# Two shared steps of layer 0 cut into pieces inside the stage of decay ratios, and the low parts of the mixed rows on VectorE

## The chip, the cores and the metric

The kernel runs on one core of one Trainium2 chip. The metric is device time in microseconds, from launch to end, and lower is better. The core has five instruction streams that run side by side and meet through semaphores: PE (TensorE), DVE (VectorE), ACT (ScalarE), POOL (GpSimd) and SP (SyncE, which here only issues DMAs).

## The reference

The program is four layers in a row over `x` of 4 x 512 x 512 (batch, time, channel). Every layer mixes the rows by a two-sided decaying sum along time, with the same side input as key and value in all layers and the running `x` as gate, and puts a feed-forward part behind it. Cut to what the change touches (layer 0; layer 1 has another router and more matrices, layers 2 and 3 are quantised):

```python
def mix(r, k, v, w, u, time_emb):                 # r = x, k = v = fside
    decay = exp(-exp(w)) * (0.5 + 0.5 * tf)       # one number per batch and channel
    ek, ekv = exp(min(k, 30)), exp(min(k, 30)) * v
    nf, df = scan(a = a * decay + ekv), scan(b = b * decay + ek)        # forward in time
    nb, db = the same scans backward in time
    euk = exp(min(u + k, 30))
    num, den = nf + nb - ekv + euk * v, df + db - ek + euk
    return sigmoid(r) * num / max(den, 1e-8) * (0.8 + 0.2 * tf)

z = mix(x, fside, fside, w, u, cond)
x = x + (shared(z) + sum over the 4 best of 16 experts of w_e * expert_e(z)) / 5
shared(z) = (silu(z @ ws1) * (z @ ws3)) @ ws2     # hidden width 1024
```

Layer 3 multiplies by weights that are rounded to a small block format (blocks of 32 share an exponent). The rounding depends on the weights alone, so it can be done at any time before layer 3; there are 48 row tiles of 128 x 512 of them.

## The kernel before, in words

`x` lives transposed in SBUF (`XT`: channel on the partition, time along the row), in 4 channel groups by 4 batches, 16 pieces of 128 x 512. There is no scheduler: each engine's function (`block.vector`, `block.scalar`, `block.gpsimd`, `block.tensor`, `block.sync`) is the written-out order of its instructions, and the `s_...` semaphores count what is done.

**The stage of decay ratios** is a loop over i = 0 to 15 (batch i // 4, channel group i % 4), one pass for each piece. PE turns the natural rows of the side input (`turn_side`), of `x` (`turn_x`) and of the mixed rows (`turn_z`) with transposes (L2083). ACT takes the turned side rows out of PSUM as `ek` (exponential) and `kt` (`begin`, L1676 and L1677), makes `euk` (`diagonal`, L1697 and L1699), takes `XT` out (L1731), makes the sigmoid `sg` (L1735), the high part `Zh` of the mixed rows (L1711) and their natural copy `zrs` (L1714), and the first guess of 1/den by a logarithm and an exponential (`guess`, L1703 to L1707). DVE does the four scans (L1204, L1206, L1224), the sums (L1212, L1230, L1247 for `den`), two steps that refine the guess (L1252, L1253), the ratio `ro` (L1255) and the product with the sigmoid (`z_mul`, L1283). POOL makes the low part `Zl` = sg - Zh (`z_lo`, L1949). In pass i, DVE finishes the ratio of i - 1; ACT's `diagonal` waits for that ratio because it overwrites `euk`. SP stores `kt`, `ek`, `ekv` (L967 to L969) and `zrs` (L955), loads the next batches (`load_side` L946, `load_x` L950), and in pass 2 zeroes three buffers in memory (L975, L977).

**The shared steps of layer 0** are 16 steps n: weight portion u = n // 4 (256 of the 1024 hidden columns), batch tt = n % 4. A step is 48 matmuls of 128 x 512 for the hidden rows (L2126: two halves m of 24, each product done as three passes high-high, high-low, low-high), a silu on ACT (L1752), the gate product on DVE (`gate`, L1318), high part on ACT (L1756) and low part on POOL (L1986), and 24 matmuls for the outputs (L2140), which DVE adds to `XT` (`add_out`, L1324, four additions). The outputs of step n - 1 are issued behind the hidden rows of step n. Between its gates DVE rounds weight tiles of layer 3 (`mx_tile`, ten instructions L1339 to L1349, table `MX_STEPS` says how many per step). SP loads the weight portions (`shared_part`, L938; POOL splits them, L1954) and the tiles' rows (`wt`, `wt_b`), and stores the rounded rows (`wo`). Step 8 begins with the router.

**The base stage of layer 1** (32 steps s, about 1290 to 1712 us) multiplies with the base matrices (L2308, 128 groups of 12 matmuls). DVE gates them in pairs (`base_pair`, L1592 and L1598), makes one ternary weight tile of layer 2 per step (`ternary`, L1354 to L1357), parts of the last decay ratios, and in the steps of `MX_BASE` one rounded tile, all with the single row buffer `wt`.

## Time and profile before

| | |
|---|---|
| median of 3 runs (lowest, highest) | 2181.74 us (2177.96, 2183.05) |
| the profiled execution's own time | 2179.97 us |
| its span, first to last instruction | 2178.3 us |
| busy share of the span | PE 80%, DVE 76%, ACT 52%, POOL 29% |
| mean granted clock of TensorE | 0.91 |
| stage of decay ratios, from the program's start to PE's first shared matmul | 228.57 us |
| from there to the router's first matmul (shared steps 0 to 7) | 133.27 us |

A row of the timeline gives start, duration, engine, source line, operation, and output and inputs by the program's names; the bracket is the time for which the engine had been idle just before, and what ended that. A row marked x4 merges four in a row.
### The profile page before, as it was taken

To read this page: it belongs to the slowest core of one execution; us is meant where nothing else is said; L and a number is where in the kernel's file an instruction comes from. 1 tells how busy PE (TensorE), PEld (TensorE's weight loads), DVE (VectorE), ACT (ScalarE), POOL (GpSimd) and SP (SyncE) were. 2 spreads that over 40 slices of the span, in tenths; PEclk is the share of its full clock that TensorE was granted. 3 is DMA by queue.
4 is the path that set the end of the run, shared out by engine and by line. 5 is a ranking of instruction groups with operands and counts; after the bars stand their busy time and mean duration, and the time that the engine had idled before them with its cause. 6 is when DMAs were issued, how large, how long until landed. Compare 5 with 4: busy or idle time off the path is not lost.

```text
span 2178.3 us, 26185 instructions
## 1 busy us (share of the span) xinstructions
PE 1748.2 (80%) x7299; PEld 1158.9 (53%) x7332; DVE 1657.8 (76%) x2800; ACT 1124.9 (52%) x1756; POOL 626.1 (29%) x447
## 2 busy tenths in 40 slices
PE   2221899977999999999687989889888858888885
PEld 1111677765444444444575767777666734444442
DVE  6799697687789899989455546766767748988885
ACT  7788212210667777777432114344231278888871
POOL 0111222376345444444531201001010013333332
PEclk6555899998999999999898989999999979999998
DMA  5643221023798877782801011221242642222112
GB/s 159 246 145 96 86 66 56 25 31 62 220 264 238 239 186 194 189 243 54 299 31 37 1 46 61 87 78 60 89 122 70 139 101 44 53 52 60 48 39 44
DMA packets 245755, 237.47 MB, mean 109 GB/s; under 512 B 98143, under 2 KB 173550, under 8 KB 245504
## 3 DMA queue, kind: packets, MB, share of 16 engines
q1 hardware_dynamic: 225616, 202.28, 31.2%
q0 software_dynamic: 20016, 33.73, 7.9%
q8 instruction: 55, 0.90, 0.2%
q14 instruction: 68, 0.56, 0.1%
HBM read 250.82 MB, written 73.73 MB: 149 GB/s over the span
## 4 chain that ended last, share of the span: by engine, by line
PE 34%; DVE 30%; issue 11%; DMA 10%; ACT 9%; SPq 3%; POOL 3%; DVEq 0%; ACTq 0%; POOLq 0%
PE bank L2235 10%; PE bank L2126 5%; PE bank L2250 4%; DMA zg<-zrow,slot_token 2%; DMA wt<-in_L_ffn_w_dram 2%; PE bank L867 2%; PE bank L2140 2%; PE bank L886 1%; DVE i L702 1%; PE bank L2231 1%; DVE XT L1324 1%; DMA wt<-in_L_ffn_w_down_dram 1%; DVE nf L1204 1%; DVE wv L1343 1%; PE bank L2162 1%
## 5 line engine op out<-in xcount | busy, mean ns | idle before, releaser
L2235 PE MATMUL bank<-ring_all,zTs 128*128 x640 | 289.6, 595 | 5.6 <-issue 3.9
L2030 POOL DMA_INDIRECT acc<-oe,slot_token x80 | 138.7, 1733 | 236.6 <-ACT oe L1810 228.9
L2235 PEld LDWEIGHTS bank<-ring_all,zTs 128*128 128x128 f32 x640 | 115.4, 190 | 124.9 <-issue 124.8
L2250 PE MATMUL bank<-ring_all,hTs 128*128 x320 | 151.3, 595 | 2.8 <-DVE hTs L1507 2.6
L2308 PE MATMUL bank<-W0h,Zh 128*128 128x512 f32 x256 | 106.6, 416 | 20.4 <-DVE sg L1592 10.0
L2308 PE MATMUL bank<-W1h,Zh 128*128 128x512 f32 x256 | 104.3, 407 | 22.5 <-DVE cwb L1592 13.2
L2083 PE MATMUL bank<-ident,sg 128*128 128x128 f32 x64 | 17.7, 432 | 117.8 <-DVE sg L1283 117.7
L2308 PE MATMUL bank<-W0h,Zl 128*128 128x512 f32 x256 | 105.0, 410 | 0.0
L2308 PE MATMUL bank<-W0l,Zh 128*128 128x512 f32 x256 | 104.7, 409 | 0.0
L2308 PE MATMUL bank<-W1h,Zl 128*128 128x512 f32 x256 | 102.9, 402 | 0.0
L2308 PE MATMUL bank<-W1l,Zh 128*128 128x512 f32 x256 | 102.5, 401 | 0.0
L1954 POOL TENSOR_TENSOR W0l<-raw,W0h 128x1024 fp32r<-128x1024 f32 x18 | 45.0, 2502 | 200.1 <-ACT W0h L1665 191.6
L2023 POOL DMA_INDIRECT zg<-zrow,slot_token x80 | 90.4, 1130 | 31.6 <-issue 22.8
L1954 POOL TENSOR_TENSOR W1l<-raw,W1h 128x1024 fp32r<-128x1024 f32 x17 | 41.3, 2427 | 189.1 <-ACT W1h L1665 189.1
L1752 ACT ACTIVATE sg<-bank 128x512 f32<-128x512 f32 x48 | 28.4, 591 | 112.6 <-PE bank L2126 80.7
L2126 PE MATMUL bank<-Zh,W0h 128*128 128x512 f32 x192 | 77.4, 403 | 10.3 <-DVE sg L1318 4.9
L2126 PE MATMUL bank<-Zh,W1h 128*128 128x512 f32 x192 | 77.5, 403 | 8.8 <-DVE prb L1395 4.6
L1324 DVE TENSOR_TENSOR XT<-XT,bank 128x512 f32<-128x512 f32 x96 | 61.5, 682 | 28.2 <-PE bank L2140 28.1
L2083 PE MATMUL bank<-ident,nat 128*128 128x128 f32 x128 | 31.2, 417 | 63.9 <-DMA nat<-in_x_dram 45.9
L1949 POOL TENSOR_TENSOR Zl<-sg,Zh 128x512 fp32r<-128x512 f32 x16 | 22.8, 1426 | 193.5 <-ACT Zh L1711 193.5
L2250 PEld LDWEIGHTS bank<-ring_all,hTs 128*128 128x128 f32 x320 | 54.5, 190 | 43.1 <-issue 43.0
L2083 PEld LDWEIGHTS bank<-ident,sg 128*128 128x128 f32 x64 | 11.8, 218 | 123.4 <-DVE sg L1283 123.4
(402 smaller groups left out, 5247.5 us busy)
## 6 DMA issues: line engine op xcount, KB each, us to landing
ring_all<-in_L_ffn_we_dram SPq DMA_DIRECT2D x240, 512.0 KB
wt<-in_L_ffn_w_dram SPq DMA_DIRECT2D x64, 256.0 KB, 3.1
ratios<-ro SPq DMA_DIRECT2D x48, 256.0 KB, 2.4
acc<-zero SPq DMA_DIRECT2D x2, 4096.0 KB, 18.6
back<-acc SPq DMA_DIRECT2D x32, 256.0 KB
r<-ratios SPq DMA_DIRECT2D x32, 256.0 KB, 3.3
raw<-in_L_ffn_ws_dram SPq DMA_DIRECT2D x24, 256.0 KB, 3.5
ek<-fek SPq DMA_DIRECT2D x18, 256.0 KB, 3.5
```

Of the source, the lines that this page charges most:

```text
L867: mm = pe.matmul(bo[:, :], ibT[:, q, :], dT[:, q, :], start=(q == 0), stop=(q == F // P - 1))
L1324: v.tensor_tensor(xt, xt, obk[d][:, :], ALU.add).then_inc(s_x, 1)
L1752: a.activation(sg[m][:, :], hbk[m][0][:, :], ACT.Silu).then_inc(s_silu, 1)
L1954: g.tensor_tensor(W[par][1][:, rows:rows + 2, :], raw[q % 2][:, :, :], W[par][0][:, rows:rows + 2, :].bitcast(F32), ALU.subtract).then_inc ...
L2023: g.indirect_dma_start(out=zg[t % NG][:, :], out_offset=None, in_=zrow, in_offset=bass.IndirectOffsetOnAxis(ap=slot_token[:, t:t + 1], axi ...
L2030: g.indirect_dma_start(out=accs[t % 2], out_offset=bass.IndirectOffsetOnAxis(ap=slot_token[:, t:t + 1], axis=0), in_=oe[t % 3][:, :], in_o ...
L2083: mm = pe.transpose(dst[:, q * P:(q + 1) * P], src(q), ident[:, :])
L2126: last = pe.matmul(hbk[m][k][:, :], W[par][w][:, c, k * HU + m * P:k * HU + (m + 1) * P], Z[act][:, c, tt * S:(tt + 1) * S], start=(c == 0 ...
L2140: mm = pe.matmul(obk[d][:, :], W[par][w][:, 4 + m, d * P:(d + 1) * P], G[g_par][act][:, m, :], start=(m == 0 and (w, act) == PASSES[0]), s ...
L2235: mm = pe.matmul(hbk[1][t % 2][:, :], zTs[t % 2][:, c, :], weights(c), start=(c == 0), stop=(c == C - 1))
L2250: mm = pe.matmul(obk[1 + t % 2][:, :], hTs[t % 2][:, m, :], weights(C + m), start=(m == 0), stop=(m == 1))
L2308: mm = pe.matmul(quad[i % 4][:, :], Z[act][:, c, ti * P:(ti + 1) * P], W[par][w][:, c, :], start=(c == 0 and (w, act) == PASSES[0]), stop= ...
```

## The change

Steps 0 and 1 (weight portion 0, batches 0 and 1) leave the stage of shared steps. Their pieces stand in the passes of the decay-ratio loop: 24 matmuls of hidden rows at the end of PE's passes 5 and 6 (step 0) and 10 and 11 (step 1), and 24 of outputs at the end of passes 9 and 14; a silu on ACT in passes 6, 7, 11, 12, a high part in 7, 8, 12, 13, the gate on DVE in 7, 8, 12, 13, the four additions in 10 and 15, the low parts on POOL. They have buffers of their own (`sg0`, in the place of `wt` and `wv`). To free PSUM banks, the side input is turned two passes ahead instead of four, in two banks instead of four, and `turn_x` and `turn_z` have one bank each instead of two. The side rows of batch b + 1 are loaded in pass 4b + 2 instead of at the end of batch b - 1. The low parts of the mixed rows move from POOL to DVE (`z_low(i - 2)` in pass i). Steps 0 and 1 had three weight tiles between them; these move to steps 3, 9 and 15 of the base stage. The weight portion parts 5, 6 and 7 are asked for one step earlier, as seen from the steps that are left.

```diff
+EARLY = 2
-    MX_STEPS = {n: 2 for n in list(range(1, 8)) + [12, 13, 14, 15] + [18, 19]}
-    MX_STEPS.update({0: 1, 8: 1, 9: 1, 10: 1, 11: 1, 17: 1})
-    MX_BASE = [k for k in range(32) if k % 3 == 2 or k >= 24]
+    MX_STEPS = {n: 2 for n in list(range(EARLY, 8)) + [12, 13, 14, 15] + [18, 19]}
+    MX_STEPS.update({8: 1, 9: 1, 10: 1, 11: 1, 17: 1})
+    MX_BASE = [k for k in range(32) if k % 3 == 2 or k >= 24 or k in (3, 9, 15)]
...
     # SP, stage of decay ratios
                 if i:
                     store_z(i - 1)
+                if c == 2 and b + 1 < NB:
+                    load_side(b + 1)
...
-            if b + 2 < NB:
-                load_side(b + 2)
-            if b == 1:
+            if b == 0:
                 shared_part(2)
...
     # SP, shared steps
+        sp.wait_ge(s_gl, 2 * EARLY)
         mx_load(0)
-        for n in range(N0):
+        shared_part(5)
+        for n in range(EARLY, N0):
...
-            if tt < 3 and q < 3 * U1:
+            if n >= 4 and tt < 3 and q < 3 * U1:
                 shared_part(q)
+            elif n in (2, 3):
+                shared_part(n + 4)
...
     # DVE
+        def z_low(i):
+            v.wait_ge(s_zh, i + 1)
+            v.tensor_tensor(Z[1][:, c, part], sg[i % 2][:, :], Z[0][:, c, part].bitcast(F32), ALU.subtract).then_inc(s_z, 1)
+        def early_gate(n, m):
+            v.wait_ge(s_silu, 2 * n + m + 1)
+            v.scalar_tensor_tensor(sg0[m][:, :], sg0[m][:, :], 1.0 / (K0 + 1.0), hbk[m][1][:, :], ALU.mult, ALU.mult).then_inc(s_g, 1)
+        def early_add(n):
+            for d in range(C):
+                v.wait_ge(s_o, 4 * n + d + 1)
+                v.tensor_tensor(xt, xt, quad[d][:, :], ALU.add).then_inc(s_x, 1)
...
             lay_forward(v, 0, i, eks[c % 2], ekvs[c % 2], 1)
+            if i >= 2:
+                z_low(i - 2)
             if i:
                 ratio_dve(v, i - 1, i - 1, euk, inv0, ro[:, :])
                 z_mul(i - 1, (c + 1) % 2, ro[:, :])
+            n = (i - 5) // 5
+            if 0 <= n < EARLY and i - 5 * n in (7, 8):
+                early_gate(n, i - 5 * n - 7)
+            if i in (10, 15):
+                early_add(i // 5 - 2)
             lay_backward(v, i, 0, i, 0)
...
     # ACT
+        def early_silu(n, m):
+            a.wait_ge(s_h, 2 * n + m + 1)
+            a.activation(sg0[m][:, :], hbk[m][0][:, :], ACT.Silu).then_inc(s_silu, 1)
+        def early_hi(n, m):
+            a.wait_ge(s_g, 2 * n + m + 1)
+            a.activation(G[n % 2][0][:, m, :], sg0[m][:, :], ACT.Copy).then_inc(s_gh, 1)
...
-            if i == (NB - 1) * C - 1:
+            if i == 2 * C - 1:
                 split_hi(2, 1, 0, 0, 4, [])
+            n = (i - 5) // 5
+            if 0 <= n < EARLY and i - 5 * n in (6, 7):
+                early_silu(n, i - 5 * n - 6)
+            if 0 <= n < EARLY and i - 5 * n in (7, 8):
+                early_hi(n, i - 5 * n - 7)
...
     # POOL
         for i in range(NB * C):
-            if i:
-                z_lo(i - 1)
...
+            if 0 <= n < EARLY and i - 5 * n in (7, 8):
+                early_lo(n, i - 5 * n - 7)
+        for r in range(EARLY):
+            split_lo(3 + r, 1, 2 * r)
+        for n in range(EARLY, N0):
...
     # PE
-        for i in range(C):
+        for i in range(2):
             turn_side(i)
         for i in range(NB * C):
             turn_x(i)
             if i:
                 turn_z(i - 1)
-            if i + C < NB * C:
-                turn_side(i + C)
+            if i + 2 < NB * C:
+                turn_side(i + 2)
+            n = (i - 5) // 5
+            if 0 <= n < EARLY and i - 5 * n in (5, 6):
+                early_hidden(n, i - 5 * n - 5)
+            if 0 <= n < EARLY and i - 5 * n == 9:
+                early_outputs(n)
...
-        for n in range(N0):
+        pe.wait_ge(s_x, 4 * EARLY)
+        for n in range(EARLY, N0):
```

What PE has to do in passes 6 and 7, before (`nat_75` holds the side rows, `nat_76` the rows of `x`, `sg_...` the mixed rows):

```order
L2083 MATMUL bank<-ident,sg_79 128x128 x4
L2083 MATMUL bank<-ident,nat_75 128x128 x4
L2083 MATMUL bank<-ident,nat_76 128x128 x4
L2083 MATMUL bank<-ident,sg_78 128x128 x4
L2083 MATMUL bank<-ident,nat_75 128x128 x4
```

And after, the end of pass 6 (its turn of the side rows, then the first and the last of 24 matmuls) and the start of pass 7:

```order
L2140 MATMUL bank<-ident,nat_75 128x128 [waits s_fev,s_nat0]
L2140 MATMUL bank<-ident,nat_75 128x128 x3
L2171 MATMUL bank<-Zh,W0h 128x512 [waits s_z,s_wlo,s_whi]
...
L2171 MATMUL bank<-Zh,W0l 128x512
L2140 MATMUL bank<-ident,nat_76 128x128 [waits s_xev,s_nat1]
L2140 MATMUL bank<-ident,nat_76 128x128 x3
L2140 MATMUL bank<-ident,sg_78 128x128 [waits s_zev,s_zm]
```

The turn of `x` that pass 7 needs now stands behind the 24 matmuls, and these behind the turn of side rows, which waits for their load (`s_nat0`).

SP at the start of the shared steps, before (`raw_70`, `raw_69`: weight portion parts; `wt`, `wt_b`: rows of the tiles):

```order
L999 DMA wt<-in_L_ffn_w_gate_dram 128x512 [waits s_zst0,s_ini]
L999 DMA wt_b<-in_L_ffn_w_gate_dram 128x512
L938 DMA raw_70<-in_L_ffn_ws_dram 128x512 [waits s_wlo]
L938 DMA raw_70<-in_L_ffn_ws_dram 128x512
L999 DMA wt<-in_L_ffn_w_gate_dram 128x512 [waits s_wd]
L1005 DMA wq_gate<-wo 128x512 [waits s_wq]
```

And after:

```order
L1001 DMA wt<-in_L_ffn_w_gate_dram 128x512 [waits s_gl,s_zst0,s_ini]
L941 DMA raw_70<-in_L_ffn_ws_dram 128x512 [waits s_wlo]
L941 DMA raw_70<-in_L_ffn_ws_dram 128x512
L1001 DMA wt_b<-in_L_ffn_w_gate_dram 128x512
L1001 DMA wt<-in_L_ffn_w_gate_dram 128x512 [waits s_wd]
L1007 DMA wq_gate<-wo 128x512 [waits s_wq]
```

The load of a weight portion part, which waits for POOL's split of an earlier part (`s_wlo`), moves ahead of the second row load, and no such load stands between the first tile and its store.

## Rows read from the trace of the kernel before

**Rows 1.** Windows: the stages (columns as described above)
```profile
31.00:226.00 195.00, 38.85 (x160) 31.65 (x160) 170.61 (x192) 157.12 (x224) 30.28 (x18) 0.51 0.45 154
226.00:362.00 136.00, 129.52 (x557) 105.98 (x558) 114.46 (x197) 26.54 (x41) 36.32 (x32) 0.97 0.24 76
```
**Rows 2.** Timeline: one pass of the decay-ratio loop
```profile
189.93 0.75 DVE L1255 SCALAR_TENSOR_TENSOR ro<-num,nncb,inv 128x512 f32<-128x512 f32 x1
...
193.12 0.60 ACT L1731 ACTIVATE XT<-bank 128x512 f32<-128x512 f32 x1
193.26 0.69 DVE L1289 SCALAR_TENSOR_TENSOR ekv<-ek,kt 128x512 f32<-128x512 f32 x1 [0.66 <-ACT kt L1677]
193.81 1.28 ACT L1735 ACT_TABLE_LOAD   x1
...
195.11 0.63 ACT L1735 ACTIVATE sg<-XT 128x512 f32<-128x512 f32 x1
195.64 0.61 ACT L1711 ACTIVATE Zh<-sg 128x512 fp32r<-128x512 f32 x1
...
196.33 1.46 POOL L1949 TENSOR_TENSOR Zl<-sg,Zh 128x512 fp32r<-128x512 f32 x1 [10.74 <-ACT Zh L1711]
196.58 1.75 DVE L1247 TENSOR_TENSOR euk<-euk,df 128x512 f32<-128x512 f32 x1
...
198.37 0.72 ACT L1703 ACTIVATE inv<-euk,edge 128x512 f32<-128x512 f32 x1 [0.33 <-DVE euk L1247]
...
202.12 0.75 DVE L1255 SCALAR_TENSOR_TENSOR ro<-num,nncb,inv 128x512 f32<-128x512 f32 x1
```
**Rows 3.** Timeline: L1247 of pass 0, in which POOL does nothing
```profile
25.63 0.68 DVE L1247 TENSOR_TENSOR euk<-euk,df 128x512 f32<-128x512 f32 x1
```
**Rows 4.** Timeline: a load of 1 MB, and PE's wait for it
```profile
170.83 0.51 SPq L950 DMA_DIRECT2D nat<-in_x_dram  x1
...
178.04 1.12 PE L2083 MATMUL bank<-ident,nat 128*128 128x128 f32 x4 [10.96 <-DMA nat<-in_x_dram]
```
**Rows 5.** Windows: the granted clock at the first shared matmuls
```profile
230.00:232.00 2.00, 2.00 (x6) 1.63 (x5) 0.00 (x0) 0.00 (x0) 0.00 (x0) 0.50 0.89 253
...
234.00:236.00 2.00, 2.00 (x11) 1.62 (x10) 1.19 (x4) 0.00 (x0) 0.00 (x0) 1.00 0.27 104
```
**Rows 6.** Timeline of PE: first shared matmuls, at either clock
```profile
228.57 0.77 PE L2126 MATMUL bank<-Zh,W0h 128*128 128x512 f32 x1 [0.84 <-POOL Zl L1949]
...
233.40 0.43 PE L2126 MATMUL bank<-Zh,W0l 128*128 128x512 f32 x1
```
**Rows 7.** Timeline of DVE: tiles and gates of steps 0 to 7
```profile
234.71 0.69 DVE L1339 TENSOR_REDUCE am<-wt 128x16 f32<-128x512 f32 x1 [8.15 <-DMA wt<-in_L_ffn_w_gate_dram]
...
239.84 0.68 DVE L1318 SCALAR_TENSOR_TENSOR sg<-sg,bank 128x512 f32<-128x512 f32 x1
...
245.78 2.54 DVE L1343 TENSOR_TENSOR wv<-wt_b,iv 128x512 f32<-128x512 f32 x1
...
263.44 0.68 DVE L1339 TENSOR_REDUCE am<-wt_b 128x16 f32<-128x512 f32 x1
...
271.11 0.69 DVE L1349 SCALAR_TENSOR_TENSOR wo<-wv,sc 128x512 bf16<-128x512 f32 x1 [1.94 <-DMA wq_gate<-wo]
...
290.09 0.69 DVE L1349 SCALAR_TENSOR_TENSOR wo<-wv,sc 128x512 bf16<-128x512 f32 x1 [1.79 <-DMA wq_gate<-wo]
...
361.02 0.68 DVE L1318 SCALAR_TENSOR_TENSOR sg<-sg,bank 128x512 f32<-128x512 f32 x1
```
**Rows 8.** Timeline: the base stage, behind step 3, in 5 and 6, behind 9
```profile
1345.64 0.87 DVE L1592 SCALAR_TENSOR_TENSOR sg<-sg,ck,bank 128x256 f32<-128x256 f32 x2 [5.28 <-ACT sg L1898]
...
1372.10 0.69 DVE L1349 SCALAR_TENSOR_TENSOR wo<-wv,sc 128x512 bf16<-128x512 f32 x1
...
1375.93 0.49 DVE L1354 TENSOR_SCALAR wt<-wt,wscale 128x512 f32<-128x512 f32 x1 [1.63 <-DMA wt<-in_L_ffn_w_dram]
...
1427.23 0.87 DVE L1592 SCALAR_TENSOR_TENSOR sg<-sg,ck,bank 128x256 f32<-128x256 f32 x2 [6.23 <-ACT sg L1898]
```

More of the change, by code:

```diff
@@ L122, in adaln_ffn_kernel @@
     G = [[sb(f"G{u}{p}", [P, 2, S], F32R) for p in "hl"] for u in range(2)]
-    nat = [sb(f"nat{u}", [P, Q, D], F32, at=g_at + u * Q * D * 4) for u in range(2)]
+    nat = [sb(f"nat{u}", [P, Q, D], F32, at=w1_at + 4 * S * 4 + u * Q * D * 4) for u in range(2)]
+    sg_at = g_at + 4 * 2 * S * 4
     Ssum = sb("Ssum", [P, T // P, HU], F32, at=g_at)
@@ L135, in adaln_ffn_kernel @@
     wv = sb("wv", [P, D], F32)
+    sg0 = [sb(f"sg0{m}", [P, S], F32, at=sg_at + 2 * S * 4 + CW_SLOTS * S * 4 + m * D * 4) for m in range(2)]
     wo = sb("wo", [P, D], BF16)
@@ L505, in out_buf @@
     def out_buf(k):
[L506 removed]
+        return wo_b if k % 2 and mx_before(4) < k < mx_before(N0) else wo
     def row_buf(k):
@@ L1478, in _ @@
         sh = 1.0 / (K0 + 1.0)
-        for n in range(N0 // 2):
-            shared_step(n, sh, n == 0, lambda k: k, we)
+        v.wait_ge(s_gl, 2 * EARLY)
+        for n in range(EARLY, N0 // 2):
+            shared_step(n, sh, n == EARLY, lambda k: k, we)
             if n == 2:
@@ L1993, in scatter_slots @@
                                          in_=pay[b][:, q, k, :], in_offset=None, bounds_check=E0 * T - 1, oob_is_err=False).then_inc(s_sct, 16)
-        for n in range(N0):
+        for r in range(EARLY):
+            split_lo(3 + r, 1, 2 * r)
+        for n in range(EARLY, N0):
             u, tt = divmod(n, 4)
@@ L2212, in _ @@
         pe.wait_ge(s_zev, NB * C)
-        for n in range(N0):
+        pe.wait_ge(s_x, 4 * EARLY)
+        for n in range(EARLY, N0):
             if n == N0 // 2:
                 router(0, n)
-            step(n, C * (n + 1) if n < 4 else None, n > 0, None, count_chosen if n >= N0 // 2 else None)
+            step(n, C * (n + 1) if n < 4 else None, n > EARLY, None, count_chosen if n >= N0 // 2 else None)
         pe.wait_ge(s_row, 16)
```

64 lines of the change are left out of this document (49 added, 15 removed).

## The prediction

> **What bounds the kernel now.** I read the windows by stage first. In the stage of decay ratios PE is busy 38.85 of 195 us at a granted clock of 0.51, while DVE has 170.61 and ACT 157.12; in the shared steps 0 to 7 PE is busy 129.52 of 136 us [rows 1]. The change moves 144 matmuls (two steps of 72) from the second place to the first. So the question is not what 144 matmuls cost PE, but what two engines that are nearly full pay for taking in their helpers, and whether PE is really what ends last in the shared steps. For that I read the timelines.
>
> One pass of the decay-ratio loop lasts 12.19 us from ratio to ratio (189.93 to 202.12) [rows 2]. DVE idles in it only 0.66 us, for ACT's `kt`. ACT has about as little: in front of its guess at 198.37 it idled 0.33 us, because `den` (L1247) comes then [rows 2]. And L1247 lasts 1.75 us beside POOL's `Zl`, where it lasts 0.68 us in pass 0, in which POOL does nothing [rows 2, 3].
>
> In the shared steps the reader is to see DVE's rows: in steps 1 to 7 DVE never waits for PE, only for the store of a rounded tile (1.94 and 1.79 us) [rows 7]; its last gate of step 7 starts at 361.02 and the router follows. DVE, not PE, sets the end there. What the change is worth there is what it takes from DVE.
>
> **The shared steps.** DVE's first tile starts at 234.71, its first tile of step 2 at 263.44: steps 0 and 1 take 28.7 us of its time [rows 7], with three tiles and four gates and four additions. That goes. Corrections, in order:
> - Step 2 has no additions of step 1 any more: four at 0.6 us, -2.4.
> - The waits for stores: SP was held by a weight portion part that waits for POOL's split, and sent the tile's store after it. In the new order no such load stands between tile and store in steps 2 and 3. What I expect late next there is nothing: the next tile's write comes 4.5 us after the last tile ended, and a store that is sent at once has landed by then, as in steps 4 to 7, where there is no such wait. So 1.94 + 1.79 go, -3.7. At worst they stay.
> - POOL now splits two portion parts while DVE's first tile runs. Beside one such split L1343 took 2.54 us instead of 0.69 [rows 7], so two cost about 3.7, and low parts that the additions covered cost 0.7 more: +4.4.
> Sum: -28.7 - 2.4 - 3.7 + 4.4 = -30.4. PE's own floor from 228.57: 408 matmuls at 0.228 us ((129.52 - 4.83) / (557 - 11)) [rows 1, 6] and 2.3 for the cold start are 95.4 us, and a few waits for the first gates; DVE's path is 132 - 30 = 102 us, so DVE still ends last, by some 4 us. Bounds: -25 (store waits stay and the splits cost double) to -33.
>
> **The passes of the ratio loop.** Low parts on DVE: L1247 gets back 1.06 (1.75 - 0.68), an addition-like row of 0.61 start to start is added, so 12.19 - 0.45 = 11.74 us a pass. ACT's limit is then 0.05 below: the 0.33 of waiting for `den` is all it had. Ten passes (5 to 14) gain 4.5 us; in passes 2 to 4 the wait for loads behind the zeroing takes the gain, and 1 us comes from the 1 MB side load that no longer competes there. -5.5.
>
> Pieces on ACT: a silu needs its table and itself, as the sigmoid does: 1.30 + 0.53 = 1.83 us start to start (193.81, 195.11, 195.64) [rows 2]; four are 7.3. Four high parts at 0.54 are 2.2. ACT has 0.05 us of slack, so +9.3. The split of a weight part moves from pass 11 to 7, where DVE waits for ACT anyway: -0.9.
>
> The Trainium skill, in ScalarE: Activation LUTs, What ACT_TABLE_LOAD costs, says that a switch of tables costs a drain of about 1.38 us besides the load, 2.66 together. By that rule each silu would cost 3.2 and the sum would be 5.5 us worse. This trace shows no drain: after the load at 193.81 of 1.28 us the sigmoid starts at 195.11 [rows 2]; I take the trace.
>
> Pieces on DVE: a gate fits into the 0.66 us of idleness in front of L1289; four cost 0.2 together. Four additions are 2.4 us, less 0.66: +1.75 in pass 10; in pass 15 ACT's tables cover some of it, +0.9. POOL's four low parts hold a scan each, half of it under ACT's lateness: +1.
>
> Pieces on PE: 24 matmuls from a cold clock. At the first shared matmuls the clock is 0.50 and a matmul takes 0.427 us; eleven have started when, after 4.83 us, it goes to 1.00 [rows 5, 6]. So a piece is 4.83 + 13 x 0.228 = 7.8 us, and 10.2 if the clock never rose. In passes 5, 9 and 14 it starts 2.9 us after the ratio and is over at 10.7, before the next pass: no cost (at 10.2 still none). In passes 6 and 10 it stands behind the turn of side rows, whose load SP issues only 6.5 us after the ratio (behind `zrs`). The like load, issued at 170.83, let PE start at 178.04, 7.2 us later [rows 4]. So the turn starts at 13.7 and the 24 matmuls at 14.8. Pass 7 starts at 11.74 + 1.83 = 13.5 (pass 11 at the same with the additions), so the piece ends at 9.0 in pass 7, `turn_x` at 9.6, and ACT, which wants it 2.44 us after the ratio (193.12 against 190.68) [rows 2], waits 7.2 us. Nothing covers this: behind it on ACT stand the sigmoid, `Zh`, `zrs` and the guess for which DVE waits. Twice: +14.4. In passes 11 and 12 the clock is warm and the other piece fits in. Bounds: the piece takes 5.5 (all warm) to 10.2, and I let the load be 2 us faster or 3 slower: 3 to 12.6 us each, 6 to 25.
>
> Sum of the stage: -5.5 + 9.3 - 0.9 + 0.2 + 2.65 + 1 + 14.4 = +21.15.
>
> **The base stage.** Three more tiles at 5.13 us (234.71 to 239.84) [rows 7] in steps 3, 9 and 15. There DVE waits 5.28 us for ACT in front of the next pair, or 6.23 in the like place behind step 9, and the tile fits into that (in step 3 with a wait for its rows, 0.3 late) [rows 8]. But the next ternary's rows can only be loaded when the tile has released `wt`: it starts 3.2 us after the tile's end (1372.10 and 0.6 to 1375.93) [rows 8]. With the tile ending where the pair now starts, at 1345.64 or 0.35 later, and the pair and its sum (1.5 us) in front of the ternary now, that is 2.05 us later than now in steps 3 and 15; in step 9 the longer wait leaves 0.65. Behind it on DVE stands `den`, for which ACT's guess waits, and behind the guess the next silus, for which the gates and PE wait. So +2.05 + 0.65 + 2.05 = +4.75. Bounds: 0, if PE's four banks take it up, and 3 x (5.13 + 1.63) = 20.3, if nothing is hidden.
>
> The second half of the shared steps, the experts and the last stage keep their work; tile numbers shift by three, with no effect that I can find.
>
> **Sum.** -30.4 + 21.15 + 4.75 = -4.5 us. On the profiled execution's 2179.97 this is 2175.5; that execution is 1.8 below the median of the runs, so against 2181.74 I say 2177. What a measurement of this kernel can tell from no change is 0.2%, 4.4 us: the forecast sits on that border.
>
> **Rivals.**
> 1. The early pieces on PE cost little: the side load lands in 6 us, the clock is warm from the turns, or ACT finds time elsewhere. For it: the load has no second one beside it. Against: the order on PE is strict, and 7.2 us were measured for a load with no second one beside it [rows 4]. With 4 instead of 14.4, the kernel is 15 us faster: 2167.
> 2. The base stage has no room (this one ends slower). Place: steps 3, 9, 15; price 6.8 us each, 20.3. It decides from 13.6 us on, where the sum crosses 0.2% above. For it: `wt` is one buffer, and behind each tile DVE waits for its next rows (1.63) [rows 8]. Against: 5.28 us of waiting in just these places. Time: 2181.74 - 30.4 + 21.15 + 20.3 = 2193.
> 3. The pieces disturb the ratio loop at more places than two: one bank for `turn_x` and `turn_z` and a lead of two passes tie each transposition to the last evacuation, and after a late pass SP's stores and loads are late too. At 5 us for each of the four pieces that I count as free, +20: 2197.
> 4. The change does not do what it says in the shared steps: PE, not DVE, would end last, with outputs waiting for low parts. Then -25 instead of -30.4: 2182.
>
> **Chances.** Forecast (its own range 2170 to 2184) 0.50, rival 1 0.21, rival 2 0.10, rival 3 0.12, rival 4 0.07. In the forecast's own range half lies below the border of 0.2% and a third within. Faster by over 0.2%: 0.26 + 0.21 = 0.47. Within: 0.17 + 0.06 = 0.23. Slower: 0.30. Range: 2163 to 2195.
>
> **What would show it.** Right: passes of 11.7 us in the loop where nothing early stands; `den` at 0.68 us everywhere; passes of about 20 us at 7 and 11, ACT's `XT` waiting there for PE, 6 to 8 us each, with the granted clock going to 1.00 inside the pieces; PE's first matmul of step 2 some 21 us later than 228.57; from there to the router 103 us instead of 133.3; no wait for a store of `wo` in steps 2 and 3; base steps 3, 9 and 15 with a tile, and the stage about 5 us longer. Wrong: no wait for `turn_x`; a switch of tables with a gap behind the load; DVE waiting for PE in steps 3 to 7; a base stage over 10 us longer.

## The result, and the profile after

The forecast was 2177 us against 2181.74. Measured, in 20 runs of each, the changed kernel takes 2186.31 us at the median (2180.53 to 2193.9) and the kernel before 2181.86 (2177.96 to 2185.3). The ratio is 1.0019, with a 95% interval of 1.0010 to 1.0028. That is 4.45 us slower between the medians (4.1 by the ratio), inside the range that was given and on the other side of the forecast. Run once more beside three of the experiments, the ratio is 1.0017 (1.0005 to 1.0029).

| | before | after |
|---|---|---|
| the profiled execution's own time, its span | 2179.97, 2178.3 us | 2183.82, 2182.1 us |
| PE's first shared matmul | 228.57 | 251.87 |
| last gate of step 7 | 361.02 | 352.34 |
| base stage, first to last ternary tile | 415.9 us | 422.3 us |
| from there to the end | 466.0 us | 473.9 us |

The windows of the changed kernel by stage (columns as before: length of the stretch, busy us and count of PE, PE's weight loads, DVE, ACT and POOL, granted clock, DMA share, GB/s): ratio loop, shared steps 2 to 7, base stage, all behind it.

```profile
31.00:249.50 218.50, 75.58 (x312) 60.73 (x312) 175.14 (x219) 166.72 (x236) 13.85 (x7) 0.77 0.42 142
249.50:353.00 103.50, 96.52 (x412) 78.34 (x412) 91.14 (x156) 21.55 (x32) 29.87 (x27) 0.97 0.30 88
1285.90:1708.20 422.30, 365.44 (x1505) 291.59 (x1504) 295.99 (x536) 138.47 (x229) 36.05 (x15) 0.95 0.27 80
1708.20:2182.10 473.90, 385.85 (x1983) 199.65 (x1981) 367.19 (x630) 330.52 (x505) 131.13 (x80) 0.91 0.28 64
```

The last two of these for the kernel before, at its own times:

```profile
1296.40:1712.30 415.90, 368.50 (x1511) 294.43 (x1510) 280.56 (x506) 138.71 (x229) 36.21 (x15) 0.95 0.26 79
1712.30:2178.30 466.00, 368.38 (x1949) 194.57 (x1981) 366.74 (x630) 330.21 (x505) 131.10 (x80) 0.94 0.28 65
```

The reader is to see three things. The first row answers to the first of [rows 1]: PE's 144 early matmuls are there, its clock is at 0.77 instead of 0.51, and DVE and ACT have some 5 and 10 us more to do; the stage has grown by more than either. The second is 8.7 us less at its end, counted from the program's start: the trade of the ratio loop for the shared steps was won, as forecast. And the last row has the same counts on DVE, ACT and POOL and the same weight loads as before (PE's own count differs because matmul records are missing in one of the traces), DVE's and ACT's busy time are within half a us, and yet it is 7.9 us longer, at a lower granted clock. At the first ternary tile the changed kernel was 10.5 us ahead (1285.9 against 1296.4); the base stage took 6.4 of that, and the last row the rest and 3.8 more.

The passes of the loop first. The timeline of the changed kernel around pass 6 and 7 (start, duration, engine, line, operation, tiles; in brackets the idle time before and what ended it); L1261 is the ratio, L1289 the product with the sigmoid, L1773 the evacuation of `XT`, L2171 the early hidden matmuls:

```profile
93.30 0.75 DVE L1261 SCALAR_TENSOR_TENSOR ro<-num,nncb,inv 128x512 f32<-128x512 f32 x1
99.95 0.69 DVE L1253 TENSOR_TENSOR euk<-euk,df 128x512 f32<-128x512 f32 x1
105.05 0.75 DVE L1261 SCALAR_TENSOR_TENSOR ro<-num,nncb,inv 128x512 f32<-128x512 f32 x1
...
119.22 1.12 PE L2140 MATMUL bank<-ident,nat 128*128 128x128 f32 x4 [11.97 <-DMA nat<-in_fside_BxSxS_dram]
119.49 0.69 DVE L1289 TENSOR_TENSOR sg<-sg,ro 128x512 f32<-128x512 f32 x1
119.99 0.78 PE L2171 MATMUL bank<-Zh,W0h 128*128 128x512 f32 x1
...
126.49 0.39 PE L2171 MATMUL bank<-Zh,W0l 128*128 128x512 f32 x1
127.35 0.60 ACT L1773 ACTIVATE XT<-bank 128x512 f32<-128x512 f32 x1 [5.36 <-PE bank L2140]
128.05 1.28 ACT L1777 ACT_TABLE_LOAD   x1
130.52 0.69 DVE L1296 TENSOR_TENSOR Zl<-sg,Zh 128x512 fp32r<-128x512 f32 x1 [2.04 <-ACT Zh L1743]
...
131.94 1.28 ACT L1751 ACT_TABLE_LOAD   x1
...
133.23 0.60 ACT L1751 ACTIVATE sg<-bank 128x512 f32<-128x512 f32 x1
...
140.07 0.69 DVE L1289 TENSOR_TENSOR sg<-sg,ro 128x512 f32<-128x512 f32 x1
```

An undisturbed pass is 11.75 us from ratio to ratio (12.19 before, [rows 2]), and `den` takes 0.69 us where it took 1.75. PE stands 12 us for the side rows; the hidden piece starts at 119.99 and ends near 126.9, and ACT, which wants `XT` right behind the ratio, idles 5.36 us. The pass is 20.58 us long (119.49 to 140.07). Pass 11 is the same with 6.98 us of waiting and 20.80 us.

The start of the loop had been booked as a gain of 1 us. It is a loss: the fifth product starts at 94.09 instead of 91.23. SP and DVE of the changed kernel, where the load of 1 MB is issued directly ahead of the zeroing (L979 and L981), and the stores of `kt`, `ek` and `ekv` behind it:

```profile
49.00 0.51 SPq L949 DMA_DIRECT2D nat<-in_fside_BxSxS_dram  x1
49.55 8.51 SPq L979 DMA_DIRECT2D acc<-zero  x2
58.11 10.41 SPq L981 DMA_DIRECT2D slots<-blank  x1
68.62 0.99 SPq L969 DMA_DIRECT2D ft<-kt  x1
...
81.16 0.69 DVE L1301 SCALAR_TENSOR_TENSOR ekv<-ek,kt 128x512 f32<-128x512 f32 x1 [7.32 <-ACT kt L1709]
```

The issue of the zeroing holds SP for 18.9 us; before it was 15.9. The stores of pass 3 stand behind it, and in pass 4 DVE idles 7.32 us in front of L1301, where it had idled 3.88.

The base stage around its step 15 (L1385 begins the ternary tile, L1380 ends a rounded one, L1624 are the gates):

```profile
1481.94 0.43 SPq L1174 DMA_DIRECT2D wt<-in_L_ffn_w_dram  x1
1486.69 0.48 DVE L1385 TENSOR_SCALAR wt<-wt,wscale 128x512 f32<-128x512 f32 x1 [3.66 <-DMA wt<-in_L_ffn_w_dram]
...
1496.28 0.69 DVE L1380 SCALAR_TENSOR_TENSOR wo<-wv,sc 128x512 bf16<-128x512 f32 x1
1497.14 0.87 DVE L1624 SCALAR_TENSOR_TENSOR sg<-sg,ck,bank 128x256 f32<-128x256 f32 x2 [0.17 <-ACT sg L1949]
1497.38 0.43 SPq L1174 DMA_DIRECT2D wt<-in_L_ffn_w_dram  x1
1501.38 0.49 DVE L1385 TENSOR_SCALAR wt<-wt,wscale 128x512 f32<-128x512 f32 x1 [2.63 <-DMA wt<-in_L_ffn_w_dram]
```

The tile of step 15 fits into the wait for ACT, as forecast (5.28 us in [rows 8], 0.17 left of it here). What follows is the wait for the rows of the next ternary tile, 2.63 us, also as forecast; it had not been there before. The row load of step 15 itself also landed later than before, 3.66 us of waiting at 1486.69 against 1.77, in a step whose predecessor has a tile in either kernel.

In the last row of the windows every one of 16 row tiles of 128 runs the same chain. Windows from one tile to the next (between the DVE instructions of L656 in each), fifth, seventh to tenth, thirteenth and fourteenth interval, changed kernel:

```profile
1844.93:1868.98 24.05, 20.82 (x118) 10.35 (x117) 21.45 (x38) 20.25 (x32) 8.18 (x5) 1.00 0.23 55
...
1893.09:1918.39 25.30, 22.27 (x118) 10.95 (x117) 21.72 (x37) 20.23 (x32) 8.19 (x5) 0.93 0.21 52
1918.39:1943.00 24.61, 21.94 (x118) 11.04 (x117) 21.72 (x38) 20.35 (x32) 8.18 (x5) 0.93 0.22 53
1943.00:1967.57 24.57, 21.90 (x118) 11.37 (x117) 21.72 (x38) 20.37 (x32) 8.18 (x5) 0.93 0.22 53
1967.57:1991.67 24.10, 20.92 (x118) 10.35 (x117) 21.43 (x38) 20.23 (x32) 8.19 (x5) 1.00 0.23 54
...
2039.81:2064.99 25.18, 22.19 (x117) 10.94 (x116) 21.72 (x38) 20.24 (x32) 8.19 (x5) 0.93 0.22 43
2064.99:2089.49 24.50, 21.95 (x117) 11.10 (x116) 21.70 (x38) 18.67 (x27) 6.95 (x4) 0.93 0.22 44
```

A tile takes 24.05 us at a granted clock of 1.00, and 24.5 to 25.3 us where the clock is at 0.93 over its stretch. Such long tiles come in groups, and a full group costs 2.3 us (25.30 + 24.61 + 24.57 less three times 24.05). The kernel before has one group (at 1942.62, 25.31, 24.63 and 24.56 us), the changed kernel a second one from 2039.81 on. Its final stretch, from the start of the last row tile's chain to the end, is 68.8 us instead of 65.6 and has a lower granted clock. The windows of that stretch in the kernel before, in the changed kernel, and in one of the experiments below that has a single group (`low_only`):

```profile
2112.70:2178.30 65.60, 40.15 (x183) 17.30 (x184) 41.39 (x59) 18.29 (x28) 18.75 (x10) 0.90 0.18 40
```

```profile
2113.28:2182.10 68.82, 45.55 (x186) 18.94 (x184) 41.44 (x59) 18.41 (x28) 18.76 (x10) 0.79 0.17 38
```

```profile
2106.53:2174.60 68.07, 44.27 (x187) 18.80 (x184) 41.44 (x59) 18.47 (x28) 18.77 (x10) 0.81 0.18 39
```

So the long final stretch is a thing of its own: it comes with a lower granted clock, and a kernel with a single group can have it too.

### The profile page after: what moved, and what is told of

Its sections match the earlier page's. It is cut to its first block, busy times and chain, and to the rows that moved or that the text cites. A ratio compares the mean times of both kernels' runs of the same rounds, so it can differ in the third digit from the quotient of the medians.

```text
span 2182.1 us, 26230 instructions
## 1 busy us (share of the span) xinstructions
PE 1764.1 (81%) x7332; PEld 1162.0 (53%) x7332; DVE 1654.7 (76%) x2816; ACT 1129.8 (52%) x1760; POOL 603.3 (28%) x431
## 4 chain that ended last, share of the span: by engine, by line
PE 33%; DVE 28%; DMA 12%; issue 11%; ACT 11%; POOL 3%; SPq 2%; ACTq 0%; DVEq 0%; POOLq 0%
PE bank L2324 9%; PE bank L2339 4%; PE bank L2214 4%; DMA wt<-in_L_ffn_w_dram 3%; DMA zg<-zrow,slot_token 2%; PE bank L870 2%; PE bank L915 2%; PE bank L2228 2%; PE bank L889 1%; DVE wv L1374 1%; DVE am L1370 1%; PE bank L2320 1%; PE bank L2250 1%; DMA wt<-in_L_ffn_w_down_dram 1%; PE bank L829 1%
## 5 line engine op out<-in xcount | busy, mean ns | idle before, releaser
L2140 PE MATMUL bank<-ident,nat 128*128 128x128 f32 x128 | 30.4, 393 | 95.6 <-DMA nat<-in_fside_BxSxS_dram 47.5
L1355 DVE TENSOR_TENSOR XT<-XT,bank 128x512 f32<-128x512 f32 x88 | 56.6, 683 | 28.2 <-PE bank L2228 28.1
L2140 PEld LDWEIGHTS bank<-ident,nat 128*128 128x128 f32 x128 | 23.1, 205 | 100.4 <-DMA nat<-in_x_dram 44.5
L2214 PE MATMUL bank<-Zl,W1h 128*128 128x512 f32 x192 | 76.3, 397 | 0.0
L2214 PE MATMUL bank<-Zh,W1l 128*128 128x512 f32 x192 | 76.1, 396 | 0.0
L870 PE MATMUL bank<-dT,ibT 128*128 128x512 bf16 x256 | 63.4, 404 | 15.0 <-DMA ibT<-ib 15.0
```

Source lines behind the costliest of these rows:

```text
L870: mm = pe.matmul(bo[:, :], ibT[:, q, :], dT[:, q, :], start=(q == 0), stop=(q == F // P - 1))
L1355: v.tensor_tensor(xt, xt, obk[d][:, :], ALU.add).then_inc(s_x, 1)
L2140: mm = pe.transpose(dst[:, q * P:(q + 1) * P], src(q), ident[:, :])
L2214: last = pe.matmul(hbk[m][k][:, :], W[par][w][:, c, k * HU + m * P:k * HU + (m + 1) * P], Z[act][:, c, tt * S:(tt + 1) * S], start=(c == 0 ...
```

## The experiments

Times are medians, each beside runs of the kernel before on the same chip; before itself was between 2177.1 and 2179.2 us there, so the ratios are what compares. "Last part" is the stretch from the last ternary tile to the end of the span. An edit that is shown in part has `...` where lines are left out.

**The piece behind the load.** On PE, in passes 6 and 10, hidden matmuls ahead of the turn of side rows:

```diff
+            if i in (6, 10):
+                early_hidden(n, i - 5 * n - 5)
             if i + 2 < NB * C:
                 turn_side(i + 2)
...
```

> The changed kernel with one exchange on PE: in passes 6 and 10 the 24 matmuls of hidden rows stand ahead of the turn of side rows. Theory A (the step of the prediction): passes 7 and 11 are long because the piece stands behind a load. Then the piece starts about 3 us after the ratio, is over before the next pass, and the passes 7 and 11 fall from 20.6 and 20.8 us to about 13.5 (the late load still delays the turn of side rows a little): 14 us less, about 2172 us. Rival: the piece itself is what costs (a cold clock and 6.5 to 7.6 us of PE in a strict order), then pass 8 and 12 or 6 and 10 grow instead, and at most 4 us are gained: about 2182 us.

Measured: 2173.27 us, ratio 0.9967 (0.9954 to 0.998). Passes 7 and 11 take 15.11 and 13.67 us, the last product starts at 236.75 instead of 249.17: 12.4 us of the 14. In time it is 11 us against the changed kernel, by the two ratios.

**The load itself.** Side rows one pass earlier:

```diff
-                if c == 2 and b + 1 < NB:
+                if c == 1 and b + 1 < NB:
                     load_side(b + 1)
```

> The changed kernel with the side rows of batch b + 1 loaded one pass earlier (4b + 1 instead of 4b + 2). Theory A: in passes 6 and 10 nothing waits for the load, passes 7 and 11 take 12.5 to 13.5 us instead of 20.6 and 20.8; in pass 2 the load is no longer issued directly ahead of the zeroing, so DVE's wait for kt (2.38 us) goes and the issue of the zeroing falls from 18.9 to about 16 us as in the kernel before: 14 + 3 = 17 us less, about 2169 us. Rival: the start (passes 3 and 4) stays as it is, since the zeroing's own bytes set it: 14 + 1.7, about 2171 us. Second rival: the piece itself costs, as for the exchange on PE: about 2182 us.

Measured: 2171.01 us, 0.9958 (0.9941 to 0.9974), 13 us against the changed kernel by the two ratios. Once more, timed beside the changed kernel:

> The changed kernel with the early load of side rows, a second time and beside the next one, since the two were run on different chips. 13 to 17 us below the changed kernel; last part 473 us with two groups.

Measured: 2165.48 us, 0.9944 (0.9928 to 0.9959), 17.0 us below the changed kernel (2182.48). The timeline with the early load, at the same place as above:

```profile
117.17 0.72 ACT L1729 ACTIVATE euk<-kt,room 128x512 f32<-128x512 f32 x1 [1.11 <-DVE ro L1261]
118.70 1.06 PE L2140 MATMUL bank<-ident,nat 128*128 128x128 f32 x4
119.51 0.59 ACT L1773 ACTIVATE XT<-bank 128x512 f32<-128x512 f32 x1
...
132.22 0.69 DVE L1289 TENSOR_TENSOR sg<-sg,ro 128x512 f32<-128x512 f32 x1
```

ACT no longer waits for `XT`. Pass 7 is 15.11 us (117.11 to 132.22) and pass 11 13.66, so pass 7 is longer than the 12.5 to 13.5 expected: what stays above 11.75 are a silu, a high part, and the split of a weight part on ACT. Together with the start (passes 3 and 4 at 16.26 and 21.06 instead of 17.66 and 22.14) the last product comes at 234.19, 15.0 us earlier. So the load is what made passes 7 and 11 long, by two experiments that take it out of the way in different ways, and the theory that blamed the piece itself falls: a piece that starts at the low clock too is over before PE is wanted.

**The low parts alone**, in the kernel before:

```diff
+            if i >= 2:
+                z_low(i - 2)
             if i:
                 ratio_dve(v, i - 1, i - 1, euk, inv0, ro[:, :])
...
         for i in range(NB * C):
-            if i:
-                z_lo(i - 1)
...
```

> The kernel before with one part of the change alone: the low parts of the mixed rows on DVE, two passes late, instead of POOL. Theory A (the prediction's step): undisturbed passes fall from 12.19 to 11.74 us, den (L1247) takes 0.68 us instead of 1.75, the stage is 4.5 to 5 us shorter and so is the time, about 2174.5 against 2179.2 us. Rival: behind the stage nothing is gained, because PE's first shared matmuls wait for the last low part, now issued by DVE ahead of its first tile: no change.

Measured: passes of 11.74 us, and this `den`:

```profile
108.39 0.68 DVE L1247 TENSOR_TENSOR euk<-euk,df 128x512 f32<-128x512 f32 x1
```

PE's first shared matmul at 223.76 instead of 228.57: the 4.8 us are there. The time is 2176.22 us, 0.9994 (0.9981 to 1.0006), so at most 4 us of them arrive at the end. In the profiled execution the last part is 471.2 us, against 466.0 and 468.9 in two executions of the kernel before. The final stretch of the last part is 68.07 us in it, the row shown above. So this gain at the front did not reach the end whole.

**The three tiles alone**, in the kernel before:

```diff
-    MX_STEPS = {n: 2 for n in list(range(1, 8)) + [12, 13, 14, 15] + [18, 19]}
-    MX_STEPS.update({0: 1, 8: 1, 9: 1, 10: 1, 11: 1, 17: 1})
+    MX_STEPS = {n: 2 for n in list(range(2, 8)) + [12, 13, 14, 15] + [18, 19]}
+    MX_STEPS.update({8: 1, 9: 1, 10: 1, 11: 1, 17: 1})
-    MX_BASE = [k for k in range(32) if k % 3 == 2 or k >= 24]
+    MX_BASE = [k for k in range(32) if k % 3 == 2 or k >= 24 or k in (3, 9, 15)]
...
```

> The kernel before with one part of the change alone: the three tiles of steps 0 and 1 in steps 3, 9 and 15 of the base stage. Theory A: the base stage gets about 7 us longer (1.7 behind step 3, 0.5 behind 9, 4.6 around 15, as in the changed kernel); in the shared steps DVE loses 15.4 us of work, but PE's own work from 228.57 leaves only about 4 us to gain there: 2182 + 7 - 4, about 2185 us. Rival 1: the base stage gets 4.75 us longer, as predicted, the rest in the changed kernel being chance: about 2183 us. Rival 2: the shared steps gain over 4 us: below 2181 us. The last stage should not change by this.

Measured: 2179.22 us, 0.9999 (0.9986 to 1.0013). The shared steps end 7.9 us earlier (last gate of step 7 at 353.16), twice what I had allowed from PE's work; the base stage takes 419.0 us, 3.1 more, the last part 468.0. So without any early piece the removal of three tiles from steps 0 and 1 gives 8 us there, and in the total nothing is left of it.

**The tiles in layer 1's shared steps 20 to 22:**

```diff
-    MX_STEPS.update({8: 1, 9: 1, 10: 1, 11: 1, 17: 1})
+    MX_STEPS.update({8: 1, 9: 1, 10: 1, 11: 1, 17: 1, 20: 1, 21: 1, 22: 1})
-    MX_BASE = [k for k in range(32) if k % 3 == 2 or k >= 24 or k in (3, 9, 15)]
+    MX_BASE = [k for k in range(32) if k % 3 == 2 or k >= 24]
...
```

> The changed kernel with its three extra tiles not in steps 3, 9, 15 of the base stage, but in steps 20, 21 and 22 of layer 1's shared steps, where DVE is busy about half the time. Theory A: the three tiles cost about 7 us in the base stage, and nothing where DVE has room; what the last stage loses against the kernel before (about 8 us in the profiled execution) has another cause and stays. Then the base stage lasts 7 us less than in the changed kernel, and the time is about 2179 us, 7 below the changed kernel and 3 below the kernel before. Theory B: the last stage loses because the base stage hands over later or in another phase, so its 8 us go too: about 2171 us. Theory C: the base stage's loss is not the tiles' (then nothing changes there, 2186 us), or steps 20 to 22 have no room after all: PE's wait for a gate grows by up to 5 us a step.

Measured: 2184.8 us, 1.0024 (1.0010 to 1.0039): no gain. The base stage falls to 417.0 us, but steps 20 to 22 take it back. From the first gate of step 20 to that of step 23 the windows of this kernel and of the changed one are

```profile
1186.10:1256.10 70.00, 58.35 (x245) 47.71 (x244) 43.80 (x104) 10.12 (x18) 12.40 (x8) 0.90 0.03 8
```

```profile
1188.05:1246.90 58.85, 55.37 (x244) 45.50 (x243) 34.17 (x84) 10.33 (x17) 12.45 (x8) 0.97 0.00 1
```

DVE is busy 34 of 58.9 us and still has no room: its idle time there is cut into waits of 0.7 to 4.7 us, and a tile of 5.1 us in front of a gate delays the gate. Only step 20, where DVE waits 8.6 us in one piece ahead of its first gate, took its tile for nothing. The last part was 468.2 us with one group of long tiles.

**The tiles into whole gaps.** One ahead of the router of layer 1 (10.79 us of waiting for PE), one in step 20, one left in base step 9, where a tile had cost 0.5 us:

```diff
+        k = mx_before(19.5)
+        mx_tile(32 + k, k, wt)
         router(1, E1)
...
```

> The changed kernel with the side rows loaded one pass earlier, and the three tiles elsewhere: one ahead of layer 1's router, where DVE waited 10.8 us for PE, one in step 20, where it waited 8.6 us, and one in step 9 of the base stage, which cost 0.5 us there. Theory: the base stage from first to last ternary tile takes about 416.5 us instead of 420.6, and layer 1's shared steps keep their length, so 4 to 6 us less than with the early load alone (2171.0): about 2166 us. Rival 1: the tile ahead of the router delays it (its rows arrive 2.5 us after the tile before), then the gain is 2 us or less. Rival 2: what the base stage gives is lost again in the last stage, as its long tiles come and go with the time of entry: 2171 us.

Measured, with the early load: 2158.53 us, 0.9916 (0.9896 to 0.9935). That is more than the theory, so the pairs with and without the early load were timed side by side:

> Early load and the three tiles elsewhere, on the same chip as the early load alone. Theory A: 6 to 9 us below it, as between the two runs on different chips (9.3 by their ratios). Theory B: 3 to 5 us, what the base stage shows.

> The changed kernel with nothing else than its three tiles elsewhere: one ahead of layer 1's router, one in step 20, one left in step 9 of the base stage. Theory A: the tiles in steps 3 and 15 cost the base stage 3 to 5 us and, through the way in which the last stage is entered, another 3 to 5 us there; then the time is 6 to 9 us below the changed kernel timed beside it, and one group of long tiles stands in the last stage instead of two. Theory B: they cost what the base stage shows and no more, 3 to 5 us. Theory C: the early loads are what made the tiles worth moving, and here it is no gain.

> The changed kernel unchanged, beside the others. Against the kernel before 1.0019 times, as at first. In a third profiled execution the last part (from the last ternary tile to the end) is 473 to 474 us again with two groups of long tiles, if they belong to this kernel; anything between 466 and 474, if they are chance.

| run together | time, us | ratio to before (95%) | base stage | last part | groups |
|---|---|---|---|---|---|
| changed kernel | 2182.48 | 1.0017 (1.0005 to 1.0029) | 420.8 | 473.5 | 2 |
| tiles elsewhere | 2174.81 | 0.9987 (0.9974 to 1.0000) | 418.1 | 469.5 | 1 |
| early load | 2165.48 | 0.9944 (0.9928 to 0.9959) | 421.0 | 472.3 | 2 |
| early load, tiles elsewhere | 2158.11 | 0.9910 (0.9891 to 0.9929) | 415.8 | 470.5 | 1 |

The tiles are worth 7.7 and 7.4 us of time, of which the base stage shows 2.8 and 5.3, and the last part 4.0 and 1.8. Theory C falls. Theory A fits the time and the number of groups in both pairs. The ratios are known to within 2.6 to 4.1 us, so neither pair alone rules out the 5 us of theory B; that both give over 7 us and lose the second group speaks against it. The windows of both stages of the kernel with only the tiles elsewhere, to be held against those of the changed kernel above:

```profile
1283.60:1701.60 418.00, 363.66 (x1509) 290.49 (x1508) 285.54 (x515) 138.48 (x229) 36.60 (x15) 0.96 0.26 79
1701.60:2171.10 469.50, 373.61 (x1950) 196.79 (x1981) 366.68 (x630) 330.22 (x505) 131.10 (x80) 0.93 0.28 64
```

And DVE around the router of layer 1 in that kernel (L1374 begins and L1384 ends a tile, L1429 begins the router, L1353 is the gate):

```profile
1159.10 0.69 DVE L1374 TENSOR_REDUCE am<-wt 128x16 f32<-128x512 f32 x1 [0.20 <-DMA wt<-in_L_ffn_w_up_dram]
1163.62 0.69 DVE L1384 SCALAR_TENSOR_TENSOR wo<-wv,sc 128x512 bf16<-128x512 f32 x1
1171.10 0.69 DVE L1429 TENSOR_REDUCE mx<-bank 128x4 f32<-128x512 f32 x1 [6.79 <-PE bank L2262]
...
1177.00 0.69 DVE L1374 TENSOR_REDUCE am<-wt 128x16 f32<-128x512 f32 x1
1181.53 0.69 DVE L1384 SCALAR_TENSOR_TENSOR wo<-wv,sc 128x512 bf16<-128x512 f32 x1
1186.28 0.69 DVE L1353 SCALAR_TENSOR_TENSOR sg<-sg,bank 128x512 f32<-128x512 f32 x1 [4.06 <-ACT sg L1807]
```

Behind each of the two tiles DVE still waits, 6.79 us for PE and 4.06 us for ACT: they are hidden whole.

**Is the last part's length chance?** Both kernels once more:

> The changed kernel once more, unchanged, for a second profiled execution. Question: from the last ternary tile (1708.16) to the end the first one took 473.9 us, the kernel before 466.0. In its row of 16 tiles of the last stage there are two groups of tiles that take 25.3, 24.6 and 24.6 us instead of 24.0, with a granted clock below 1.00 inside; the kernel before has one such group. Theory A: where the groups fall is chance in each execution, so this time their number or place differs and the last part takes anything from 466 to 474 us. Theory B: they belong to this kernel, then the same tiles (7 to 9, 13 and 14) are long again and it takes 473 to 474 us. In both the ratio loop's passes 7 and 11 take 20.6 and 20.8 us within 1 us, and the base stage from first to last ternary tile 422.3 us.

> The kernel before once more, unchanged. Theory A (chance): its last part differs from the 466.0 us of the first execution by some us, with another number of groups of long tiles. Theory B (the kernel's own): one group, tiles 9 to 11, 466 us again. The base stage takes 415.9 us in both.

The changed kernel: last part 473.3 us, the same tiles long (seventh to ninth, thirteenth and fourteenth interval), and in the third execution of the table again. The kernel before: 468.9 us, one group, one tile later than at first. These were single executions, 2177.15 us for the changed kernel and 2177.56 for the kernel before: one execution of each doesn't show a difference of 4 us. Over all 17 profiled executions, the six with early pieces and tiles in base steps 3, 9 and 15 (three of the changed kernel, two of the early load, one of the exchange on PE) have two groups and 472.3 to 473.9 us. The other eleven have one group: ten with 466.0 to 471.2 us, and one with 473.1 us, in which 4.6 us of work were put in (below). Early pieces without the tiles in steps 3 and 15 have one group, and so have the tiles without early pieces; in these runs it takes both. So the second group isn't chance. What in the front of the program sets it is not found.

The 6.1 us between the two kernels (means of three and two executions) are 2.5 us for the second group, 3.2 us for the final stretch (68.8 against 65.6 and 65.7) and 0.4 us for the entry, which by itself varies more than that. The final stretch is 65.6 or 65.7 us in three executions (the two of the kernel before and `tiles_2022`) and 67.8 to 68.8 in the fourteen others, so its length doesn't go with the groups alone.

Two attempts to shift the entry by work that does nothing, in the kernel before:

```diff
+        v.wait_ge(s_wq, done)
+        for _ in range(7):
+            own_w(v.memset(wv[:, :], 0.0))
```

> The kernel before with seven memsets of a 128x512 buffer on DVE ahead of the base stage, which shift all behind them by about 3.5 us and do no work. Theory A (the last stage depends on when and how it is entered): its last part (466.0 and 468.9 us in two executions of the kernel before, 473.9 and 473.3 in two of the changed kernel) comes out another way, with two groups of long tiles or with the long end, and the time differs from before by anything from 0 to 8 us, not by the 3.5 us put in. Theory B: a shift changes nothing but itself: 466 to 469 us again, and the time is 3.5 us above before, within 1 us.

> The kernel before with the same seven memsets on DVE, now behind the last step of the base stage and ahead of the sums that PE waits for. Theory A: as in the other one, another number or place of the groups of long tiles, and a difference that isn't the 3.5 us put in (here PE also stands longer, so the granted clock can fall at the entry). Theory B: 466 to 469 us plus 3.5 us, no more.

The first tested nothing: the memsets fell into a wait of DVE for ACT that lasts 11.44 us in the kernel before (6.02 us of it passed ahead of them and 0.59 behind), the first ternary tile started no later (1289.85), the time is 2177.14, ratio 1.0000 (0.9989 to 1.0012). The last part was 471.1 us with one group. In the second the seven memsets took 0.66 us each, 4.6 together; one group, last part 473.1, which is 468.5 without them, as theory B has it. But the time is 1.0043 times before (1.0028 to 1.0057), 8.4 us between the medians, with 4.6 put in; the interval begins at 6.1. What is put in ahead of the last stage costs more than itself. The profiled execution has a place for part of it: its final stretch is 68.1 us instead of 65.6. That the shift is the cause of that isn't shown, since `low_only` and others have the long stretch with nothing put in.

**A version that beats both.** On top of early load and tiles elsewhere, the zeroing of the two large buffers in eight pieces over passes 1, 2 and 4, the slot buffer's in pass 5, and each load of `x` ahead of the store of mixed rows (the three weren't tried apart):

```diff
+                if c == 3 and b + 1 < NB:
+                    load_x(b + 1)
                 if i:
                     store_z(i - 1)
...
+                for piece in {1: (0, 1, 2), 2: (3, 4, 5), 4: (6, 7)}.get(i, ()):
+                    q = piece % 4
+                    sp.dma_start(accs[piece // 4].rearrange("(q p) d -> p q d", p=P)[:, 4 * q:4 * q + 4, :],
...
```

> The kernel with the early load of side rows and the three tiles elsewhere (2158.5 us beside 2177.1), and in it the zeroing of the two 4 MB buffers in eight pieces of 1 MB, issued by SP in passes 1, 2 and 4, the slot buffer in pass 5, and each load of rows of x ahead of the store of mixed rows. Theory: passes 3 and 4 (16.3 and 20.7 us there, against 11.75 undisturbed) are long because the kt, ek and ekv stores of pass 3 stand behind 15.9 us of zeroing on SP's queue; in pieces they cost 12 to 14 us each, so 9 to 12 us less: about 2148 us. Rival: the zeroing's 8.4 MB take some 22 us of all DMA engines wherever they stand (380 GB/s), and passes 2, 3, 5 get longer instead: 2155 us or no gain.

Measured: 2150.05 us, 0.9875 (0.9860 to 0.9890). SP and DVE in passes 1 to 4:

```profile
38.02 2.56 SPq L982 DMA_DIRECT2D acc<-zero  x3
49.28 3.40 SPq L982 DMA_DIRECT2D acc<-zero  x3
...
73.36 0.69 DVE L1307 SCALAR_TENSOR_TENSOR ekv<-ek,kt 128x512 f32<-128x512 f32 x1 [0.66 <-ACT kt L1717]
```

The issue takes 2.6 and 3.4 us where the whole took 15.9 in one go with the early load (18.9 in the changed kernel), and DVE's wait for `kt` in pass 4 is the ordinary 0.66 us. Passes 3 and 4 are 16.27 and 11.74 us: the 9 us come from pass 4, pass 3 keeps what it had, among it the splits of two weight parts on ACT and POOL.

## Why the prediction was wrong

- *Passes of 11.7 us, `den` at 0.68:* right, in the changed kernel and alone (4.8 us in the ratio loop).
- *Passes 7 and 11 at 20 us, ACT waiting 6 to 8 us for `XT`:* right (20.58 and 20.80; 5.36 and 6.98). The cause was right too: without the load ahead of the piece 12.4 to 15.0 us come back. The granted clock inside the piece rose after six matmuls in pass 6 and after eleven in pass 10, as I had taken it for both; at 0.427 us against 0.23 that is 1.0 of the 1.6 us between the two waits. In the third execution of the changed kernel it was the other way round (eleven and six, passes of 21.85 and 19.83 us).
- *The start of the loop, 1 us better:* wrong, 2.9 worse. I counted the load that no longer competes with load and zeroing at the start, and not that its new place is directly ahead of the zeroing on the same queue. The pieces that I took for free were free (passes 5, 9 and 14 at 11.75 us), so rival 3 falls, and rival 1 with the waits above. PE's first shared matmul is 23.3 us later, not 21.15.
- *Shared steps, −30.4:* DVE's gate of step 7 comes 8.7 us earlier, after 23.3 lost, so −32.0; within the bounds. No wait for a store of `wo`, as said. PE never became the end of it (rival 4 falls). The ratio loop was 2.2 us worse and these steps 1.6 us better than forecast, so that the two together came out at −8.7 against −9.25 is in part luck.
- *Base stage, +4.75:* right. In three executions of the changed kernel it lasts 422.3, 420.1 and 420.8 us against 415.9 and 415.8: 5.2 us on average. Rival 2, with no room at all and 20 us, falls. Step by step the tile of step 3 costs 1.7 us in each of the three and that of step 9 0.4 to 0.6, near the 2.05 and 0.65 of the sum; around step 15 it is 2.6 to 4.6 instead of 2.05, and the later row load there (3.66 us of waiting against 1.77) I hadn't in the sum.
- *The last stage keeps its work, "with no effect that I can find":* this is the step that failed. It keeps its work and takes 473.6 instead of 467.4 us (means of three and of two executions), 6.1 us at a price of zero: a second group of long tiles and a final stretch at a lower granted clock. The stages between the last gate of step 7 and the first ternary tile I had at zero too. They add 1.1 us in the means, but vary much more from one execution of the same kernel to the next (935.4 and 929.7 us before; 933.6, 929.7 and 937.7 in the changed kernel). The means of the profiled executions give −8.9 + 1.1 + 5.2 + 6.1 = +3.5 us, and 4.45 were measured; my sum had −9.25 + 0 + 4.75 + 0. None of my rivals had a stage that changes its time without any change in its code.
- *The tiles* hang on it. By [rows 8] I priced them at 4.75 us in the base stage; in the time they are worth 7.4 to 7.7 us against a place in whole gaps. With that alone put right the sum would be −1.7 us, less than a measurement can tell from no change. The other part of the 6.1 us, the long final stretch, is still there with the tiles ahead of the router and in step 20 (68.0 us), not with them in steps 20 to 22 (65.7), and isn't explained.
- *The early silus:* the table load at 131.94 lasts 1.28 us and the silu starts at 133.23, so nothing stands between them. By the rule of the Trainium skill (ScalarE: Activation LUTs, What ACT_TABLE_LOAD costs) another 1.38 us would; the trace of after doesn't show it either, and the sum without it was the right one.

Timed runs of the changed kernel spread over 13.4 us, those of before over 7.3. The range of 2163 to 2195 took the measured 2186.31 in, but not by a rival that came true. What in the front of the program decides whether the last stage has one or two groups of long tiles and a long or short final stretch, and why a shift ahead of it costs more than itself, stays open.

## What to carry to other kernels

Work moved into a stage that another engine bounds is cheap where its place in a strict order has nothing late ahead of it: one line's exchange on PE, or a load issued one pass earlier, was worth 11 to 17 us here, more than the whole change was forecast to bring. Filler work goes into waits that are longer than itself in one piece; a busy share of 58% said nothing, and a row with 8 to 11 us in its bracket said all. And a stage in which the granted clock falls now and then isn't a constant in a sum: give it its own range, and profile an unchanged kernel more than once before a difference of 5 us is explained: between step 7 and the base stage two executions of the kernel before differ by 5.7 us.
